# Expert gathers and sums, second layer statistics and q/k/v projection as one block pipeline over five batches of nodes

## The diff under test

The gathers and sums, `norm_stats`, the small section and `project("qkv", ...)` are taken out, and one section takes their place. The recycling of the semaphores now stands before it. The statistics of a batch of blocks are turned into scale and shift as soon as the batch is summed. The batches have 4, 5, 6, 6 and 5 blocks. From the second batch on, sums stand on VectorE's program between the steps of the projection. `X` is stored in five parts. Gathers read `place_i` directly. Two of the three parts of q (`Q3`) are copied by ScalarE, the third is written by the subtraction itself. The loops are unrolled.

```diff
-            with ExitStack() as ph2:
-                ring = ph2.enter_context(nc.sbuf_tensor("i_ring", [P, GROUP, 2, D], F32))
...
-                    for k in range(GROUP):
-                        add((FULL + 1) // GROUP - 1, k)
-
-        norm_stats("ln2")
...
-                    def _(sp):
-                        sp.dma_start(rows(x2_d), X[:, :, :]).then_inc(x_out, 16)
...
-                project("qkv", Z, KC, [(t, D) for t in aw[1:]], add_biases, 5, norm_of=X, ringed=(kv, (kv_d,)),
-                        keeps=False)
...
+                RING, STAGES = 6, 3
+                EDGES = [0, 4, 9, 15, 21, BLOCKS]
+                GATHERED = FULL + 1
+                PLACE = [0, 512, 512 + D]
...
+                def ends_at(g):
+
+                    return EDGES[g] - STAGES
+
+                def sums_at(t):
+
+                    g = next(g for g in range(1, len(EDGES) - 1) if t <= ends_at(g))
+                    begin = ends_at(g - 1) + 1 if g > 1 else 0
+                    turns, count = ends_at(g) + 1 - begin, EDGES[g + 1] - EDGES[g]
+                    return range(EDGES[g] + (t - begin) * count // turns, EDGES[g] + (t + 1 - begin) * count // turns)
...
+                @block.gpsimd
+                def _(pool):
+                    for b in range(GATHERED):
+                        wait_count(pool, added, 2 * (b - RING + 1))
+                        for m in range(2):
+                            pool.indirect_dma_start(ring[:, b % RING, m, :], None, y_d[:, :],
+                                                    bass.IndirectOffsetOnAxis(ap=place_i[:, b, m:m + 1], axis=0))\
+                                .then_inc(landed[b % RING], 16)
+
+                @block.tensor
+                def _(pe):
...
+                    pe.wait_ge(attn_in, 16 * 2 * len(attn))
+                    turn(0)
+                    turn(1)
+                    for b in range(BLOCKS):
+                        pe.wait_ge(zt_set, b + 1)
+                        wait_count(pe, taken, 2 * (b - 1))
+                        for m in range(3):
+                            for c in range(KC):
+                                last = nc.tensor.matmul(po[b % 2][:, PLACE[m]:PLACE[m] + D], zt[:, b % 2, c, :], aw[1 + m][:, c, :],
+                                                        start=(c == 0), stop=(c == KC - 1))
+                            if m == 0:
+                                last.then_inc(product, 1)
+                        last.then_inc(product, 1)
+                        turn(b + 2)
...
+                @block.scalar
+                def _(act):
...
+                    for t in range(BLOCKS + 1):
+                        for g in range(1, len(EDGES) - 1):
+                            if t == ends_at(g):
+                                root(g)
+                        copy_turned(t + 1)
+                        if t < BLOCKS:
+                            act.wait_ge(q_set, t + 1)
+                            nc.scalar.activation(Q3[:, t, 0, :], qf[:, t % STAGES, :], ACT.Copy).then_inc(hi_set, 1)
+                        if t:
+                            act.wait_ge(first_rest, t)
+                            nc.scalar.activation(Q3[:, t - 1, 1, :], qf[:, (t - 1) % STAGES, :], ACT.Copy).then_inc(mid_set, 1)
+                        normed(t + STAGES)
...
+                    def take(b):
+                        k = b % STAGES
+                        dve.wait_ge(product, 2 * b + 1)
+                        nc.vector.tensor_tensor(qf[:, k, :], po[b % 2][:, 0:D], ab[1][:, :], ALU.add).then_inc(q_set, 1)
+                        dve.wait_ge(product, 2 * b + 2)
+                        wait_count(dve, sent[k], 16 * (b // STAGES))
+                        nc.vector.tensor_tensor(kv[:, k, 0:D], po[b % 2][:, PLACE[1]:PLACE[1] + D], ab[2][:, :], ALU.add).then_inc(taken, 1)
+                        nc.vector.tensor_tensor(kv[:, k, D:RW].rearrange("p (n d) -> p n d", d=HD + 1)[:, :, 0:HD],
+                                                po[b % 2][:, PLACE[2]:PLACE[2] + D].rearrange("p (n d) -> p n d", d=HD),
+                                                ab[3][:, :].rearrange("p (n d) -> p n d", d=HD), ALU.add).then_inc(taken, 1)
...
+                    for b in range(EDGES[1]):
+                        add(b)
+                    ends_begin(0)
+                    ends_finish(0)
+                    for t in range(BLOCKS + 2):
+                        if t <= ends_at(len(EDGES) - 2):
+                            for b in sums_at(t):
+                                add(b)
+                        for g in range(1, len(EDGES) - 1):
+                            if t == ends_at(g):
+                                ends_begin(g)
+                        if t >= 2:
+                            second_part(t - 2)
+                        if t < BLOCKS:
+                            wait_count(dve, second_rest, t - 2)
+                            take(t)
+                        for g in range(1, len(EDGES) - 1):
+                            if t == ends_at(g):
+                                ends_finish(g)
+                        if 1 <= t <= BLOCKS:
+                            first_part(t - 1)
```

More of the change, by code:

```diff
@@ L138, in gnn_program @@
         shift = keep("shift", [P, BLOCKS])
+        share = [keep(f"m_share{i}", [P, BLOCKS]) for i in range(2)]
+        place_i = keep("m_place_i", [P, BLOCKS, 2], I32)
         attn = ("skip", "q", "k", "v")
@@ L1158, in gnn_program @@
             top_v = [sb(f"m_top{i}", [P, BLOCKS]) for i in range(2)]
-            share = [sb(f"m_share{i}", [P, BLOCKS]) for i in range(2)]
-            place_i = sb("m_place_i", [P, BLOCKS, 2], I32)
             expert_of = sb("m_expert_of", [1, MT + 2], I32)
@@ new lines, in gnn_program @@
+                GATHERED = FULL + 1
+                PLACE = [0, 512, 512 + D]
+                ring = ph.enter_context(nc.sbuf_tensor("i_ring", [P, RING, 2, D], F32))
+                stage = ph.enter_context(nc.sbuf_tensor("i_stage", [P, STAGES, KC, P], F32))
+                zt = ph.enter_context(nc.sbuf_tensor("i_zt", [P, 2, KC, P], F32))
+                kv = ph.enter_context(nc.sbuf_tensor("a_kv", [P, STAGES, RW], F32))
+                qf = ph.enter_context(nc.sbuf_tensor("a_qf", [P, STAGES, D], F32))
@@ new lines, in gnn_program @@
+                pt = [ph.enter_context(nc.psum_tensor(f"i_pt{k}", [P, KC, P], F32)) for k in range(2)]
+                po = [ph.enter_context(nc.psum_tensor(f"i_po{k}", [P, 2 * 512], F32)) for k in range(2)]
+                landed = [sem(f"i_landed{k}") for k in range(RING)]
+                sent = [sem(f"i_sent{k}") for k in range(STAGES)]
+                (added, seen, chain, var_set, root_set, ends_ready, staged, turned_, zt_set, product, q_set, taken, hi_set,
+                 first_rest, mid_set, second_rest, ones_set) = (sem(f"i_{n}") for n in (
+                     "added", "seen", "chain", "var_set", "root_set", "ends_ready", "staged", "turned", "zt_set", "product",
+                     "q_set", "taken", "hi_set", "first_rest", "mid_set", "second_rest", "ones_set"))
@@ new lines, in gnn_program, with batch_of @@
+                block = ph.enter_context(nc.Block())
+                assert EDGES[0] == 0 and GATHERED < BLOCKS and EDGES[1] > STAGES
+                def batch_of(b):
+                    return max(g for g in range(len(EDGES) - 1) if EDGES[g] <= b)
+                def ends_at(g):
[5 more added lines that the diff above has]
+                    return range(EDGES[g] + (t - begin) * count // turns, EDGES[g] + (t + 1 - begin) * count // turns)
@@ new lines, in _, with store_x @@
+                @block.sync
+                def _(sp):
+                    sp.dma_start(src_i[:, :], srct_d[:, :]).then_inc(tables_in, 16)
+                    sp.dma_start(dl[:, :], dlt_d[:, :]).then_inc(tables_in, 16)
+                    sp.dma_start(at_blk[:, :], blk_d[:, :]).then_inc(tables_in, 16)
+                    sp.dma_start(first8[:, :], first_d.rearrange("(c k) -> k c", k=U)[0:1, :]
+                                 .broadcast_to([HEADS, STEPS]), allow_slow_non_contiguous=True).then_inc(tables_in, 16)
+                    sp.dma_start(link8[:, :], link_d[0:1, :].broadcast_to([HEADS, SLOTS + 1])).then_inc(tables_in, 16)
+                    sp.dma_start(pen_f[:, :], link_d[1:2, 0:SLOTS].broadcast_to([HEADS, SLOTS])).then_inc(tables_in, 16)
+                    def store_x(g):
+                        lo, hi = EDGES[g], EDGES[g + 1]
+                        sp.wait_ge(added, 2 * min(hi, GATHERED))
+                        sp.dma_start(rows(x2_d, hi)[:, lo:hi, :], X[:, lo:hi, :]).then_inc(x_out, 16)
+                    store_x(0)
+                    for b in range(BLOCKS):
+                        sp.wait_ge(taken, 2 * (b + 1))
+                        sp.dma_start(kv_d[b * P:(b + 1) * P, :], kv[:, b % STAGES, :]).then_inc(sent[b % STAGES], 16)
+                        for g in range(1, len(EDGES) - 1):
```

(100 more changed lines are left out.)

## The program it belongs to

```python
x = x + _L0_gnn_ref(_layernorm(x), ...)
# mixture of experts: the two best experts of a node, weighted by a softmax
...
y = jnp.einsum('teh,ehd->ted', h, W2) + b2
out = jnp.einsum('ted,te->td', y, combine)
x = x + out
# third layer, on the normalised x
x = _layernorm(x)          # (x - mean) / sqrt(var + 1e-5) over the 256 features
q = (x @ Wq + bq).reshape(n, HEADS, D)
k = (x @ Wk + bk).reshape(n, HEADS, D)
v = (x @ Wv + bv).reshape(n, HEADS, D)
logits = jnp.einsum('ehd,ehd->eh', q[dst], k[src]) / jnp.sqrt(jnp.float32(D))
...
```

## The kernel as it stood

| What | Value |
|---|---|
| median of three runs | 2055.31 us (2054.57 to 2062.44) |
| the profiled execution, its own time | 2055.77 us |
| its span in the profile | 2053.8 us |
| granted clock of TensorE, mean over the span | 0.89 |
| gathers and sums, first gather to last statistics | 966.5 to 1033.6 us |
| scale and shift of all blocks | 1034.8 to 1036.9 us |
| filling, store of `X` and table loads | 1038.4 us to the first normalisation at 1049.7 us |
| projection, first normalisation to last cast | 1049.7 to 1134.3 us |
| VectorE busy from 1060 to 1120 us | 50.84 us |
| TensorE busy from 1060 to 1120 us | 57.52 us |
| one `bn_stats` of a block on VectorE | 0.43 us |
| gather of `i_ring`, issue to landing (median) | 2.8 us |

### Profiler output for the unedited kernel

How to read it: one execution, slowest core, us unless ns; L and a number is a source line. 1 busy time by engine, 2 the same in 40 slices (tenths; PEclk the granted TensorE clock), 3 DMA queues, 4 the chain that set the end, 5 groups by cost and what they waited for, 6 DMA issues and landing times. The chain is left out here.

```text
span 2053.8 us, 35348 instructions
## 1 busy us (share of the span) xinstructions
PE 1588.8 (77%) x8997; PEld 1140.3 (56%) x8998; DVE 1303.8 (63%) x2696; ACT 644.7 (31%) x1587; POOL 753.6 (37%) x798
## 2 busy tenths in 40 slices
PE   3499999699963099996059588888888888738997
PEld 2466777566653066664048355555555555526886
DVE  8787666322254022222658698999889998694982
ACT  3555555400023122221022023332333333556332
POOL 7200000030002601112700677777777776355000
PEclk9699999899965599998579699999999999878999
DMA  5345322155640211121332777777777775300001
GB/s 152 39 157 193 122 113 87 49 198 193 222 157 31 97 59 64 64 64 51 102 120 85 212 221 216 207 210 206 219 214 210 208 213 152 119 0 31 4 0 62
DMA packets 117283, 263.04 MB, mean 128 GB/s; under 512 B 23806, under 2 KB 67187, under 8 KB 116731
## 3 DMA queue, kind: packets, MB, share of 16 engines
q0 software_dynamic: 41856, 133.37, 22.6%
q1 hardware_dynamic: 66639, 119.51, 17.2%
q10 hardware_dynamic: 8652, 8.43, 1.4%
HBM read 198.15 MB, written 63.49 MB: 127 GB/s over the span
## 5 line engine op out<-in xcount | busy, mean ns | idle before, releaser
L1809 POOL DMA_INDIRECT early<-kv_d,src_i x198 | 226.9, 1146 | 167.9 <-POOLq L1733 107.9
L1866 PE MATMUL a_pm<-a_msg,a_oh 128*128 128x264 f32 x832 | 286.9, 459 | 0.1
L1936 ACT ACTIVATE a_total<-a_pm x416 | 162.4, 390 | 363.7 <-PE a_pm L1866 324.6
L1843 PE MATMUL a_pq<-a_Q,a_oht 128*128 x1248 | 202.8, 297 | 43.3 <-DVE a_oht L2006 24.4
L1843 PEld LDWEIGHTS a_pq<-a_Q,a_oht 128*128 128x128 bf16 x1248 | 124.8, 102 | 132.7 <-issue 100.4
L311 PE MATMUL b_pc<-G,X 128*128 128x384 bf16 x925 | 196.4, 326 | 0.0
L582 ACT ACTIVATE X<-b_pb 128x400 bf16<-128x400 f32 x296 | 148.5, 504 | 116.1 <-PE b_pb L922 115.7
L754 DVE TENSOR_TENSOR early<-iota_k,slot_key 128x1600 bf16<-128x1600 bf16 x148 | 146.4, 989 | 55.1 <-PE b_pb L922 54.8
L922 PE MATMUL b_pb<-early,oh_b 128*128 128x200 bf16 x1184 | 155.9, 253 | 16.0 <-DVE early L754 11.1
L1809 POOL DMA_INDIRECT X<-kv_d,src_i x130 | 142.9, 1099 | 39.6 <-issue 39.3
L1866 PEld LDWEIGHTS a_pm<-a_msg,a_oh 128*128 128x128 f32 x832 | 135.1, 204 | 31.7 <-issue 7.3
(11 more groups left out here) (400 smaller groups left out, 3066.6 us busy)
## 6 DMA issues: line engine op xcount, KB each, us to landing
cg_d<-X SPq DMA_DIRECT2D x33, 800.0 KB, 3.4
c_ring<-cg_d SPq DMA_DIRECT2D x33, 800.0 KB, 4.5
a_dlrow<-dlr_d SPq DMA_DIRECT2D x26, 512.0 KB
m_w<-in_L_ffn_W SPq DMA_DIRECT2D x16, 512.0 KB, 9.8
zs_d<-zero SPq DMA_DIRECT2D x7, 1024.0 KB, 6.7
m_zin<-zs_d SPq DMA_DIRECT2D x56, 128.0 KB, 2.0
y_d<-m_y POOLq DMA_DIRECT2D x56, 128.0 KB, 2.0
kv_d<-a_kv SPq DMA_DIRECT2D x26, 260.0 KB, 2.0
```

Source lines behind the costliest of these rows:

```text
L1809: pool.indirect_dma_start(kvr[g % KV // 2][:, g % 2, :], None, kv_d[:, :], bass.IndirectOffsetOnAxis(ap=src_i[:, g:g + 1], axis=0))\
L1843: done = nc.tensor.matmul(pq[p % PQ][:, k, :], oht[:, i % 2, 2 * j + k, :], q_rows[:, m * D:][:, bass.ds(where[k], D)], start=(k == 0 and ...
L1866: nc.tensor.matmul(pm[:, bass.ds(banks["at"][k % 8], VW)], oh[:, k, :], msg[:, s % MSGS, :], start=False, stop=False, skip_group_check=Tru ...
L1936: nc.scalar.activation(total[:, bass.ds(banks["to"][k % 8], VW)], pm[:, bass.ds(banks["of"][k % 8], VW)], ACT.Copy).then_inc(taken, 1)
```

## Forecast, written ahead of the run

VectorE was to bound the overlapped stretch; its terms summed to 130.5 us, 37 us less than before. With 2 us put on TensorE's clock, the time was 2055.3 - 35 = 2020 us, between 2010 and 2036 us 8 times in 10.

## On the chip

Run time went down by 2.7%.

| | before | after |
|---|---|---|
| median | 2056.54 us (4 runs, 2054.57 to 2062.44) | 1998.68 us (4 runs, 1996.74 to 2007.63) |
| ratio to before | | 0.9725, 95% interval 0.9694 to 0.9756 |
| the profiled execution, its own time | 2055.77 us | 2007.63 us |
| its span | 2053.8 us | 2006.0 us |
| last expert store issued to first gather of the attention | 958.3 to 1138.2: 180.0 us | 962.8 to 1080.6: 117.8 us |

The change takes 57.9 us off (50 to 63 by the interval), where 35 were forecast. Inside the profiled executions the changed stretch is 62.2 us shorter. The attention behind it has the same code, and its length varied from 717.2 to 730.1 us over the six kernels profiled here; the profiled execution of the changed kernel has the longest and lies 9 us above the median.

A forecast was written before the change was run, and what follows sets the result against it.

The forecast's parts named there:

- recycling ahead of the gathers: Start of the new stretch: the recycling of semaphores moves ahead of the gathers, 1.5 us.
- first batch of four blocks, to its scale and shift: After the recycling: eight gathers, a landing, the last sum and the batch's ends, 17 us.
- steps 0 and 1, with five sums: First two projection steps: they hold five sums, wait for gathers and start TensorE at the lower clock, about 16 us.
- steps 2 to 18, with three ends of batches: Middle of the pipeline: VectorE steps of about 3.9 us, 67 us, plus three further ends of 2 us, 6 us.
- seven steps without sums, and draining: End of the pipeline: seven steps at TensorE's 3.05 us, 21 us, plus 2 us to drain.
- loss of TensorE's clock, beyond the first two steps: In the new stretch: TensorE, three quarters busy, may lose its clock; 2 us put on that.
- The step that failed: Steps 2 to 18: five VectorE operations, 2.1 us, and one sum with statistics, 1.5 us; with gaps about 3.9 us.
- VectorE becomes the limit: In the overlapped stretch VectorE carries both parts and limits: about 3.9 us a step with a sum, against TensorE's 3.05.
- The strongest way to a loss that was named: Clock at 0.50 through the stretch, and sums holding product buffers 1 us in 19 steps: about 2075 us; slower: 0.03.
- The time between the two parts: Old stretch, between the GpSimd-bound gathers and the TensorE-bound projection: 16 us of ends, section changes and table loads.
- Nothing after the stretch should change: Behind the replaced stretch: no change in time expected, so the stretch's 35 us carry to the whole kernel.

## Afterwards

### Why the prediction had the direction right and the size wrong

The kernel went from 2056.5 to 1998.7 us, 57.9 us less; the forecast was 35 us less, 2020 us, with a range of 2010 to 2036 us that the time fell below. The main cause of the gain is the one that was named: the gathers and sums, which took 67 us with TensorE idle, now run under the projection. With one batch in place of five, which undoes the overlap, the kernel took 2037.0 us, 38.3 more. What failed is mainly one term of the sum, the length of a step.

The terms, as the prediction put them, and what the trace of the changed kernel has, counted from the kernel before's first gather to its last operation (168 us). A step is VectorE's work on one block of the projection; in steps 2 to 18 a block of the next batch is summed too:

| Term | forecast | measured |
|---|---|---|
| recycling ahead of the gathers | 1.5 us | 0.6 us |
| first batch of four blocks, to its scale and shift | 17 us | 14.9 us |
| steps 0 and 1, with five sums | 16 us | 14.0 us |
| steps 2 to 18, with three ends of batches | 73 us | 57.9 us |
| seven steps without sums, and draining | 23 us | 21.3 us |
| loss of TensorE's clock, beyond the first two steps | 2 us | about 2 us, inside the 57.9 |
| sum | 132.5 us | 108.7 us |
| end of the last section, before to after | no gain counted | 3.0 us gained |

- **The step that failed: "five operations of 0.42 us, 2.1 us, and one sum with statistics, 1.5 us, with gaps about 3.9 us".** A step with a sum measured 3.03 us. The five operations start 0.33 us apart and cost 1.67 us in all, 0.43 less than put; the sum with its statistics costs 1.36 us, 0.14 less (the rows had 1.40); and the 0.3 us of gaps, for which no row was given, are not there. Over 17 steps, 0.87 us each is 15 us, more than half of the miss. Half of it is a misreading: the mean duration of a group was taken for what an operation costs the engine. In the trace of the kernel before it could already be read that it is less, as operations listed with 0.41 us start 0.33 us after each other. The Trainium skill (Perfetto Trace Analysis, section Optimizing Scalar/DVE Operations) says that the data-access overhead of an operation counts about twice in its profiled latency, since the write-acknowledgement half overlaps with the next instruction. The trace agrees that listed operations overlap, here by 0.08 us out of 0.41. The rows of the kernel before:

```profile
1129.07 0.41 DVE L1714 TENSOR_TENSOR a_kv<-qkv_po,early 128x256 f32<-128x256 f32 x1
1129.40 0.28 DVE L1716 CAST a_Q<-a_qf 128x256 bf16<-128x256 f32 x1
```

- **That VectorE becomes the limit was right, but only just.** With two small copies of q put back on VectorE, a step with a sum went from 3.03 to 3.56 us and the kernel from 1998.7 to 2010.4 us. TensorE alone needs 2.81 us for a block, so the two engines were 0.2 us apart in these steps, where the forecast had 0.9. With one batch, where no step has a sum, the same two copies changed nothing (2037.4 against 2037.0 us).
- **The clock.** The prediction had TensorE three quarters busy and 2 us lost. About 2 us were lost, but by another path. In the steady steps TensorE was 92 to 98% busy at a granted clock of 1.00, from 1020 to 1060 us, because the steps were shorter. The loss came at the first end of a batch within the pipeline: TensorE stood for 3.92 us, the next block's matmuls took 5.30 us instead of 2.8, and VectorE waited 2.03 us for them. With the copies on VectorE such stops were longer, three more blocks took 5.4 to 5.5 us, and VectorE waited 6.3 us in all behind them; of the 16 us by which the stretch from the last expert store to the attention grew, 9 are the longer steps and most of the rest is this. So the 2 us came out by luck, not by the reason given. The strongest way to a loss that was named, the clock at 0.50 through the whole stretch, did not come about.
- **The stops themselves were overlooked.** At each end of a batch ScalarE waits for VectorE's variances before it takes the square root, and the copy of the next transposed block, which TensorE needs, stands behind that root in ScalarE's program. TensorE waited 8.8 us for such copies in the changed kernel and 16.7 with the copies of q on VectorE. A copy placed ahead of the root would not have to wait for it; no run has that order, so what it would give is open.
- **The time between the two parts** was read right as a part of the gain, 16 us from the last gather's sums to the first normalisation, but not what it was made of. Some 7 us of it were one order of issue: the store of all of `X`, issued ahead of six table loads, held them up (5.79 us for the first instead of 0.33), and every engine waited at the end of that section. With that store issued last and nothing else changed, the kernel before took 2048.2 instead of 2057.1 us. On this the Trainium skill (Perfetto Trace Analysis, section DMA Instruction — HWDGE (DVE, Sync)) says that a DMA engine can begin on a transfer before all its descriptors are generated, in particular when there are more of them than the descriptor buffer holds. No run here shows that buffer, so why the issue behind the store took 5.79 us stays open.
- **The end of the section** was left out of the sum. Before, the last store of `kv_d` could be issued only after the last cast of q, and the attention began 3.2 us after that cast. Now a block's `kv` row is released before the parts of q are finished, and the attention begins 0.3 us after the last operation.
- **"Nothing after the stretch should change"** held as far as can be told: the attention took 730.1 us in the profiled execution of the changed kernel and 717.2 to 727.5 in the profiled executions of the other kernels, with the same code in all.

With one batch the joined section is still about 20 us faster than the kernel before, and its stretch 22.4 us shorter. Of these, 7 us are the order of the store and 3 us the end of the section. Another 5 us are the shorter projection (79.7 against 84.6 us). In the kernel before, a product buffer came free only with a block's last cast, TensorE waited for that cast 2.7 us in all, and steps took 2.86 and 3.24 us in turn; now the buffer comes free before q's parts are made and a step takes 2.81. No run changed that release alone, so this cause is read from the traces and not shown; the place of the two copies of q is ruled out, as they cost nothing with one batch. The remaining 7 us or so lie ahead of the first normalisation, where two ends of sections are gone, and were not taken apart.

### What to carry to other kernels

To size a pipeline that one engine will limit, read the start-to-start distance of back-to-back operations in a timeline, not the mean duration of their groups (here 0.33 against 0.41 us), and add no gaps that no row shows: together they made a step 3.9 us instead of 3.03, and a forecast gain of 35 us out of one of 50. Before rebuilding stages, look at what each section's end waits for: one line moved in the old kernel gave 7 us of the stretch, 9 of the kernel's time by the medians. In a pipeline with two engines near the limit, moving small operations to a third engine paid twice here, by shorter steps and by a clock that was kept; where the engine had slack it paid nothing. And look at the order of a third engine's program too: an operation that waits for one engine holds up what stands behind it for another.

### What the runs showed of the hardware that was not expected

- Operations of VectorE on 128 by 256 float32 that do not wait for each other start 0.33 us apart and are listed with 0.41 to 0.43 us; a copy to bfloat16 is listed with 0.28 us and costs 0.20. An operation that needs the result of the one right before it starts 0.45 us after it.
- A transfer of 3.4 MB (3,328 rows of 1 KB) issued on SyncE's queue made the next issue on that queue take 5.79 us and the three behind it 1.1 to 1.2 us. With it issued last, the same loads took 0.29 to 0.34 us to issue, except one with 1.26.
- A short stop of TensorE at the end of a batch can be followed by the lower clock. After stops of 3.92 us in the changed kernel, and of 5.66, 4.19 and 3.13 us with the copies on VectorE, the next 12 matmuls took 5.3 to 5.5 us, nearly all at 0.50 (1.2 GHz); after one of 3.70 us they took 4.5 us; after stops of 2.89, 1.53 and 0.47 us they took about 2.86 us at 1.00 (2.4 GHz).
